# Experts' rows by plain scatters to rows of token and choice, added up when combining

## The diff under test

`parts` replaces `x2sum`: one row for each token and choice, 16384 rows of 512. Layer 0's attention writes zeros to it in 128 stores; the experts' scatters write to it without adding and leave out unused slots, and each waits only for the scatter that used its buffer before. `combine` loads eight rows a token and the row of `x1`, and adds them on VectorE. `route` no longer stores `x2sum` and loads weights for later stages. The ternary weights are made at the start of `experts`. The tail's product is float32 over 64 rows, the two halves of the slots on the two halves of TensorE's rows.

```diff
+                def fill(n):
+                    sp.dma_start(t["parts"].rearrange("(p m) h -> p m h", p=P)[:, n, :], zeros[:]).then_inc(zero_out, 16)
+                sp.wait_ge(zero_ready, 1)
                 for u in range(1, NU):
-                    sp.wait_ge(s_full, 2 * PER * u)
+                    for n in range(FILLS):
+                        sp.wait_ge(s_full, 2 * PER * (u - 1) + 2 * PER * (n + 1) // FILLS)
+                        fill((u - 1) * FILLS + n)
...
                 def store(n):
                     sp.dma_start(t["x1"][n * P:(n + 1) * P, 0:H], x1[n % 4][:]).then_inc(x1_out[n % 4], 16)
-                    sp.dma_start(t["x2sum"][n * P:(n + 1) * P, :], x1[n % 4][:]).then_inc(x1_out[n % 4], 16)
...
+                    if 3 <= n < 3 + len(loads_ahead):
+                        dst, src = loads_ahead[n - 3]
+                        sp.dma_start(dst, src).then_inc(ahead_in, 16)
...
                 def scatter(e, b):
-                    if not isinstance(e, int) or e >= 1:
-                        pool.wait_ge(y_out[1 - b], visits(e, b) * (16 * CT) + 16 * CT * b)
+                    if not isinstance(e, int) or e >= 2:
+                        pool.wait_ge(y_out[b], visits(e, b) * (16 * CT))
...
-                        pool.indirect_dma_start(t["x2sum"], bass.IndirectOffsetOnAxis(ap=to[b][:, c:c + 1], axis=0), y[b][:, c, :], None,
-                                                compute_op=ALU.add).then_inc(y_out[b], 16)
+                        pool.indirect_dma_start(t["parts"], bass.IndirectOffsetOnAxis(ap=to[b][:, c:c + 1], axis=0), y[b][:, c, :], None,
+                                                bounds_check=S * TOPK - 1, oob_is_err=False).then_inc(y_out[b], 16)
...
-                pe.wait_ge(const, 2)
+                pe.wait_ge(const, 3)
+                pe.wait_ge(quant, 1)
+                pe.matmul(ps_y[:, 0, 0:1], ones[:], mass[:], start=True, stop=True).then_inc(quant_mm, 1)
+                pe.wait_ge(quant, QUANT_OPS)
...
+                pe.wait_ge(quant, QUANT_OPS + 1)
...
                         pe.matmul(ps_y[:, c, :], hid[b][:, slots], dn[b][:, 0, :], start=True, stop=False)
-                        pe.matmul(ps_y[:, c, :], split[b][:, slots], dn_high[b][:], start=False, stop=False)
-                        mm = pe.matmul(ps_y[:, c, :], split[b][:, slots], dn_low[b][:], start=False, stop=True)
+                    for c, rows in enumerate((slice(0, IB), slice(P - IB, P))):
+                        mm = pe.matmul(ps_y[:, c, :], tail[b][rows, :], dn[b][rows, 1, :], start=False, stop=True)
...
-                    for half in (slice(0, IB), slice(P - IB, P)):
-                        act.activation(dn_high[b][half, :], dn[b][0:IB, 1, :], ACT.Copy).then_inc(dn_high_ready, 1)
+                    act.activation(dn[b][P - IB:P, 1, :], dn[b][0:IB, 1, :], ACT.Copy).then_inc(dn_twice, 1)
...
-                def split_weights(e, b):
-                    dve.wait_ge(dn_high_ready, 2 * e + 2)
-                    for half in (slice(0, IB), slice(P - IB, P)):
-                        dve.tensor_tensor(dn_low[b][half, :], dn[b][0:IB, 1, :], f32(dn_high[b][0:IB, :]), ALU.subtract).then_inc(dn_low_ready, 1)
...
-                    sp.dma_start(z[n % 8][:], token_tile(t["x2sum"], n)).then_inc(z_in[n % 8], 16)
+                    sp.dma_start(part[n % RING][:], t["parts"].rearrange("(p i k) h -> p i k h", p=P, k=TOPK)[:, n, :, :]).then_inc(part_in[n % RING], 16)
+                    sp.dma_start(x1[n % RING][:], t["x1"][n * P:(n + 1) * P, 0:H]).then_inc(part_in[n % RING], 16)
...
-                        dve.wait_ge(z_in[n % 8], 16 * (n // 8 + 1))
-                        v = c.mark(dve.bn_stats(stats[b][:], z[n % 8][:]))
+                        p = part[n % RING]
+                        dve.wait_ge(part_in[n % RING], 32 * (n // RING + 1))
+                        if n >= 4:
+                            dve.wait_ge(x2_ready, n - 3)
+                        done(dve.tensor_tensor(p[:, 0:4, :], p[:, 0:4, :], p[:, 4:8, :], ALU.add))
+                        done(dve.tensor_tensor(p[:, 0:2, :], p[:, 0:2, :], p[:, 2:4, :], ALU.add))
+                        done(dve.tensor_tensor(p[:, 0, :], p[:, 0, :], p[:, 1, :], ALU.add))
+                        dve.tensor_tensor(z[n % 4][:], p[:, 0, :], x1[n % RING][:], ALU.add).then_inc(summed, 1)
+                        dve.wait_ge(summed, n + 1)
+                        v = c.mark(dve.bn_stats(stats[b][:], z[n % 4][:]))
```

More of the change, by code:

```diff
@@ L290, in attention0 @@
         bv = ph.sb("bv", [P, H])
+        zeros = ph.sb("zeros", [P, H])
         raw, den = both[:, 0, :], both[:, 1, :]
@@ L317, in attention0 @@
         ctx_ready, ctx_out = ph.sem("ctx_ready"), ph.sem("ctx_out")
-        NCONST = 8
+        zero_ready, zero_out = ph.sem("zero_ready"), ph.sem("zero_out")
+        NCONST, FILLS = 8, 8
         def item(n):
@@ L461, in _ @@
                         put_shift(u + 1)
+                for n in range((NU - 1) * FILLS, TOPK * NT):
+                    fill(n)
                 put_context(NU - 1)
                 sp.wait_ge(ctx_out, 16 * NU)
+                sp.wait_ge(zero_out, 16 * TOPK * NT)
             @block.tensor
@@ L701, in divide @@
                     dve.reciprocal(rden[:, at], den[:, at]).then_inc(rden_ready, 1)
+                dve.memset(zeros[:], 0.0).then_inc(zero_ready, 1)
                 for n in range(PAIRS * NQ):
@@ L1121, in route @@
         weight = [ph.sb(f"weight{b}", [P, PAIR, E]) for b in range(2)]
-        dump = ph.sb("dump", [P, CAP // P, H])
+        choice = ph.sb("choice", [P, PAIR * TOPK])
         unused = ph.sb("unused", [P, E])
-        spare = ph.sb("spare", [P, CAP // P])
+        which = ph.sb("which", [P, E])
+        which_int = ph.sb("which_int", [P, E], U32)
+        tile_int = ph.sb("tile_int", [P, E], U32)
+        tile_of = ph.sb("tile_of", [P, E])
         chosen = ph.sb("chosen", [P, NT, E], BF16)
@@ L1172, in store_weights @@
                                  weight[r % 2][:]).then_inc(weight_out[r % 2], 16)
+                loads_ahead = [(ahead["wf"][:].rearrange("p (c o) -> p c o", c=HC), t["wffn"].rearrange("(c p) o -> p c o", p=P)),
+                               (ahead["beta"][:], t["beta"]), (ahead["row"][:], t["bffn"].partition_broadcast(P)),
+                               (ahead["wv"][:], t["wv1"].rearrange("(c p) o -> p c o", p=P)), (ahead["bv"][:], t["bv1"].partition_broadcast(P)),
+                               (ahead["wq"][:], t["wq1"].rearrange("(c p) o -> p c o", p=P)), (ahead["wk"][:], t["wk1"].rearrange("(c p) o -> p c o", p=P)),
+                               (ahead["bq"][:], t["bq1"]), (ahead["bk"][:], t["bk1"]), (ahead["cs"][:], t["rope1"])]
                 sp.dma_start(wo[:], t["wo0"].rearrange("(c p) o -> p c o", p=P)).then_inc(wo_in, 16)
@@ L1386, in places @@
                     dve.tensor_scalar(valued[b][:, :, 0, :], hit[:], row[:, 0:1], None, ALU.mult).then_inc(hot_ready, 1)
-                    for i in range(PAIR):
-                        ks = slice(i * TOPK, (i + 1) * TOPK)
-                        dve.tensor_scalar(valued[b][:, ks, 1, :], hit[:, ks, :], float(2 * r + i - NT), None, ALU.mult).then_inc(hot_ready, 1)
+                    dve.scalar_tensor_tensor(valued[b][:, :, 1, :], choice[:].unsqueeze(2).to_broadcast([P, PAIR * TOPK, E]),
+                                             float(TOPK * (2 * r - NT)), hit[:], ALU.add, ALU.mult).then_inc(hot_ready, 1)
                     dve.wait_ge(c_full, r + 1)
@@ L1420, in _, with experts @@
                 for h in range(2):
[L1421 to L1427, removed]
+                    done(dve.tensor_scalar(which[:], ps_s[h][:, 1, :], float(TOPK * NT), None, ALU.add))
+                    done(dve.tensor_copy(which_int[:], which[:]))
+                    done(dve.tensor_scalar(tile_int[:], which_int[:], 3, None, ALU.logical_shift_right))
+                    c.mark(dve.tensor_scalar(unused[:], ps_s[h][:, 1, :], 0.0, float(S * TOPK), ALU.is_equal, ALU.mult))
+                    done(dve.tensor_copy(tile_of[:], tile_int[:]))
+                    done(dve.scalar_tensor_tensor(which[:], ps_s[h][:, 0, :], float(TOPK * NT), which[:], ALU.mult, ALU.add))
+                    c.mark(dve.scalar_tensor_tensor(token_of[:, :, h], tile_of[:], float(P), ps_s[h][:, 0, :], ALU.mult, ALU.add))
+                    done(dve.tensor_tensor(part_of[:, :, h], which[:], unused[:], ALU.add))
+def experts(nc, t, token_of, part_of, ahead, last):
     IA, IB = P, INTER - P
     CT = CAP // P
-    tokens = token_of[:].rearrange("p e c -> p (e c)")
+    QUANT_OPS = 10
+    tokens, parts = token_of[:].rearrange("p e c -> p (e c)"), part_of[:].rearrange("p e c -> p (e c)")
     with ExitStack() as stack:
@@ L1436, in experts @@
         dn = [ph.sb(f"dn{b}", [P, 2, H]) for b in range(2)]
[L1439 to L1442, removed]
+        tail = [ph.sb(f"tail{b}", [P, P]) for b in range(2)]
         at = [ph.sb(f"at{b}", [P, CT], U32) for b in range(2)]
```

(108 more changed lines are left out.)

71 lines of the change are left out of this document (24 added, 47 removed).

## The program it belongs to

```python
probs = jax.nn.softmax(x @ router_weight.T, axis=-1)
topw, topi = jax.lax.top_k(probs, 8)
topw = topw / jnp.sum(topw, axis=-1, keepdims=True)
pos = ...                                    # place of (token, choice) in its expert
xe = jnp.zeros((E, C, H), x.dtype).at[flat_e, pos].set(x_rep, mode='drop')
g, u = jnp.split(jnp.einsum('ech,ehf->ecf', xe, gate_up_proj), 2, axis=-1)
ye = jnp.einsum('eci,eih->ech', jax.nn.silu(g) * u, down_proj)
y_flat = jnp.where((pos < C)[:, None], ye[flat_e, jnp.minimum(pos, C - 1)], 0.0)
y = jnp.sum(y_flat.reshape(-1, 8, H) * topw.reshape(-1, 8)[..., None], axis=1)
x = _layernorm(x + y)
```

## Baseline

| what | us |
|---|---|
| time, median of 3 runs (lowest, highest) | 2767.21 (2762.82, 2775.09) |
| profiled execution, its own time | 2765.82 |
| span of the profile | 2764.0 |
| TensorE busy | 2458.4 (89%) |
| VectorE busy | 1742.6 (63%) |
| ScalarE busy | 1190.4 (43%) |
| GpSimd busy | 1642.8 (59%) |

### Its profile

One profiled execution on the slowest core, in us unless ns is written; L12 is line 12 of the kernel. 1 busy time (PEld: TensorE's weight loads), 2 busy tenths in 40 slices (PEclk: granted clock), 3 DMA queues, 4 the chain that ended last, 5 costly groups with the idle time before them and its releaser, 6 DMA issues. The chain is left out here.

```text
span 2764.0 us, 42240 instructions
## 1 busy us (share of the span) xinstructions
PE 2458.4 (89%) x16082; PEld 1264.2 (46%) x16082; DVE 1742.6 (63%) x2574; ACT 1190.4 (43%) x1549; POOL 1642.8 (59%) x711
## 2 busy tenths in 40 slices
PE   8899999999999999867699999999595788888888
PEld 3344444444444444335577777777352222222244
DVE  5767677766776777149555444444266877777457
ACT  1105555555555555624133333333221465556633
POOL 1006999988988989831256656565136376458633
PEclk9999999999999999989699999999797999999998
DMA  6523435343543343553399999999711000000032
GB/s 224 192 58 82 93 83 124 82 96 83 125 107 87 85 92 66 115 170 124 114 254 255 244 242 248 239 252 246 209 68 39 16 9 19 11 13 5 9 111 84
DMA packets 160680, 330.08 MB, mean 119 GB/s; under 512 B 19728, under 2 KB 72592, under 8 KB 151056
## 3 DMA queue, kind: packets, MB, share of 16 engines
q0 software_dynamic: 39696, 145.77, 24.7%
q1 hardware_dynamic: 120832, 182.17, 20.3%
HBM read 180.30 MB, written 79.17 MB: 94 GB/s over the span
## 5 line engine op out<-in xcount | busy, mean ns | idle before, releaser
L677 DVE TENSOR_REDUCE at_top<-at_pair 128x2 f32<-128x1024 f32 x512 | 622.4, 1221 | 270.4 <-PE at_pair L511 270.4
L369 POOL TENSOR_TENSOR at_acc<-at_acc,at_prob 128x2048 f32<-128x2048 f32 x155 | 721.1, 4652 | 101.7 <-DMA at_prob<-at_prob 78.5
L615 ACT ACTIVATE at_prob<-at_pair 128x1024 f32<-128x1024 f32 x512 | 523.2, 1026 | 490.6 <-PE at_pair L533 467.7
L533 PE MATMUL at_pair<-at_q,at_k 64*128 64x512 f32 x2048 | 416.2, 486 | 0.0
L1005 DVE TENSOR_REDUCE at_top<-at_pair 128x2 f32<-128x1024 f32 (+3 forms) x320 | 329.9, 1060 | 115.2 <-PE at_pair L895 58.8
L981 ACT ACTIVATE at_prob<-at_pair 128x1024 f32<-128x1024 f32 (+3 forms) x320 | 281.2, 896 | 216.5 <-PE at_pair L882 116.1
L511 PE MATMUL at_pair<-at_k,at_q 64*128 64x512 f32 x2048 | 342.7, 416 | 12.8 <-issue 8.4
L1539 PE MATMUL ex_ps_g<-ex_xeT,ex_gu 128*128 128x256 f32 x1536 | 346.3, 382 | 0.0
L1509 POOL DMA_INDIRECT mid_x2sum<-ex_y,ex_to x128 | 206.1, 1610 | 210.5 <-issue 158.2
L1539 PEld LDWEIGHTS ex_ps_g<-ex_xeT,ex_gu 128*128 128x128 f32 x1536 | 290.0, 192 | 37.7
L547 PE MATMUL at_ps_v<-at_prob,v 128*32 128x512 f32 x2048 | 274.1, 607 | 2.6 <-ACT at_both L621 2.6
(11 more groups left out here) (238 smaller groups left out, 3200.8 us busy)
## 6 DMA issues: line engine op xcount, KB each, us to landing
at_prob<-at_prob POOLq DMA_DIRECT2D x65, 1024.0 KB, 7.4
ex_gu<-in_gate_up SPq DMA_DIRECT2D x64, 768.0 KB, 6.1
mid_qk<-at_k SPq DMA_DIRECT2D x64, 256.0 KB
ex_dn<-in_down SPq DMA_DIRECT2D x64, 256.0 KB, 4.4
at_k<-mid_qk SPq DMA_DIRECT2D x8, 1024.0 KB, 8.4
at_q<-mid_qk SPq DMA_DIRECT2D x32, 256.0 KB, 6.5
at_q<-mid_qk SPq DMA_DIRECT2D x128, 64.0 KB, 5.6
mid_ctx<-at_ctx SPq DMA_DIRECT2D x32, 256.0 KB, 2.3
```

The costliest lines, as they stand in the source:

```text
L369: pool.tensor_tensor(acc[u % 2][:], acc[u % 2][:], prob[s % NP][:], ALU.add).then_inc(pool_done, 1)
L533: mm = pe.matmul(to[:, r, :], k[g % 2][p][at, kt * P:(kt + 1) * P], q[u % 3][p][o][at, :], start=False, stop=(o == 1))
L615: act.activation(prob[s % NP][:, 2 * p:2 * p + 2, :], bank("score", 2 * s + p)[:], ACT.Exp, scale=D ** -0.5).then_inc(exp_done, 1)
L677: dve.reduce_max(top[u % 2][:, 2 * p:2 * p + 2, j, part], bank("top", n)[:], AX).then_inc(top_done, 1)
```

## Forecast, written ahead of the run

It took experts as bound by TensorE with DMA close behind, and combining as becoming bound by VectorE. Terms -28 - 5 + 24 + 30 + 8 + 2 = +31 us, shaded to +23, gave 2790 us, range 2745 to 2830.

## Measured

The edit cost 2.0% of the run time.

The kernel after takes 2822.93 us (median of 4 runs, 2820.15 to 2826.39) beside 2768.39 us for the kernel before (4 runs): ratio 1.0197, 95% interval 1.0181 to 1.0213. It is slower by 54.5 us, against a forecast of about 23 us.

A forecast was written before the change was run, and what follows sets the result against it.

The forecast's parts named there:

- Combining's additions: Combining: four additions a tile, 4.7 us a tile, 75 us for 16 tiles on VectorE; stage about 30 us longer.
- the loads run beneath the additions: Combining: loads of 2.4 MB a tile at 400 GB/s need 6 us a tile and are hidden under VectorE's work.
- The zeros at about 2 us: Layer 0's attention: writing 33.5 MB of zeros at a DMA share of 0.42 costs about 2 us.
- The old scatters' cost of 28 us: Experts: without the read half of each scatter, most transposes' waits for gathered rows go, saving about 28 us.
- The tail's product at +24 us: Experts: four one-pass products, 0.92 us, become two float32 products of two passes, 1.3 us; +24 us over 64 experts.
- The 5 us at the experts' end: End of the experts' stage: one scatter no longer waits for the one before, saving about 5 us.
- The shading of 8 us: Whole kernel: the sum of +31 us was lowered to +23, since relieved DMA engines may give more.
- The ternary weights at +8 us: Start of the experts' stage: making the ternary weights holds up the first expert by about 8 us.
- Routing at 0: Routing: the prediction's sum has no term for this stage.

## Review

### Why the prediction was right or wrong

The forecast said slower by about 23 us, 2790 us in a range of 2745 to 2830; measured were 2822.9 us, slower by 54.5. The direction held, the size did not. The main cause of the loss is in the combining stage, where VectorE now adds eight rows a token before a tile can be normed: the stretch from the first to the last tile's statistics grew by 41.3 us. The second is the writing of 33.5 MB of zeros during layer 0's attention, 21.1 us.

The terms of the forecast beside what the two traces show (in us; the last column adds up to 54.1, the difference of the spans):

| term | forecast | measured |
|---|---|---|
| writing zeros in attention | +2 | +21.1 |
| routing | 0 | +8.7 |
| ternary weights before the first expert | +8 | +5.9 |
| experts, first to last transpose (scatters -28, tail product +24) | -4 | -16.6 |
| last transpose to combining's first load | -5 | -9.8 |
| combining, first load to last rotation | +30 | +48.2 |
| layer 1's attention and the end | 0 | -3.4 |
| taken off for relieved DMA engines | -8 | |

The steps that failed are the size of two terms, the zeros (19 us short) and combining (18 us short), and routing, which was put at nothing (8.7 us). That the experts' stage gained 13 us more than its terms hid a part of it.

**Combining's additions: the mechanism was right, the term of 30 us too small.** The forecast put 75 us of additions on 61 us of VectorE's old work, 136 us in all, and left 28 us for filling and draining. From the first addition to the last rotation VectorE was busy 147.7 us (123.16 + 24.58 in the stretches below). Less the additions that is 61.3 us, so the old work was right, and the additions were 86.4 us and not 75:

```profile
L1880 DVE TENSOR_TENSOR cb_part<-cb_part 128x2048 f32<-128x2048 f32 x16 | 36.5, 2281 | 20.7 <-DMA cb_x<-mid_x 20.5
L1881 DVE TENSOR_TENSOR cb_part<-cb_part 128x1024 f32<-128x1024 f32 x16 | 25.7, 1605 | 0.5
...
L1882 DVE TENSOR_TENSOR cb_part<-cb_part 128x512 f32<-128x512 f32 x16 | 13.1, 819 | 0.6
...
L1883 DVE TENSOR_TENSOR cb_z<-cb_part,cb_x 128x512 f32<-128x512 f32 x16 | 11.1, 692 | 0.5
```

(VectorE's groups of the kernel after: busy, mean ns, idle before.) At their medians, 2276, 1225, 693 and 692 ns, the additions of a tile take 4.9 us and those of 16 tiles 78 us, close to the forecast. The other 8 us are four additions of 64 that each took 2.0 us longer, three of 1024 elements (3.25 us) and one of 512 (2.72 us). Just these four began while GpSimd's product for the rotations (with the sine) was running; additions that were under way when such a product began kept their length. Two of the four (start, duration; in brackets the idle time before):

```profile
2043.60 3.00 POOL L1776 TENSOR_TENSOR cb_by_sin<-cb_ab,ahead_cs 128x1024 f32<-128x1024 f32 x1 [62.65 <-ACT cb_ab L1854]
2044.43 2.72 DVE L1882 TENSOR_TENSOR cb_part<-cb_part 128x512 f32<-128x512 f32 x1
...
2050.28 2.72 POOL L1776 TENSOR_TENSOR cb_by_sin<-cb_ab,ahead_cs 128x1024 f32<-128x1024 f32 x1 [3.68 <-ACT cb_ab L1854]
2050.83 3.25 DVE L1881 TENSOR_TENSOR cb_part<-cb_part 128x1024 f32<-128x1024 f32 x1
```

No run moved GpSimd's product away, so that it is the cause is read from the trace and not shown by a run. The Trainium skill, in "VectorE: DVE Perf Modes", section "The TRN2 errata", gives a float32 addition of two tensors as (N + 151) / 0.96 ns, which is 2291 ns for 2048 elements and 691 ns for 512. The trace agrees, with a median of 2276 ns and 692 ns.

The rest of what combining took beyond its term is mostly the first tile: 8.1 us pass from its load to its first addition, where 2.8 us passed from the first load to the first statistics before.

Where the additions fall matters too. VectorE's busy time in the head of the stage, from the first data to the last tile's statistics, and behind it, in the kernel before:

```profile
1973.80:2055.50 81.70, 66.22 (x250) 40.75 (x250) 46.71 (x103) 26.67 (x47) 15.78 (x6) 0.88 0.51 186
2055.50:2101.60 46.10, 38.47 (x112) 20.13 (x112) 25.02 (x33) 10.48 (x17) 17.63 (x6) 0.91 0.12 36
```

and in the kernel after:

```profile
1988.40:2116.40 128.00, 71.70 (x248) 45.62 (x248) 123.16 (x156) 27.21 (x47) 19.19 (x6) 0.75 0.82 323
2116.40:2159.10 42.70, 35.05 (x104) 18.61 (x104) 24.58 (x31) 10.38 (x17) 17.83 (x6) 0.90 0.12 39
```

(start and end, length, then busy time of TensorE, weight loads, VectorE, ScalarE and GpSimd, granted clock, DMA share, GB/s). All additions fall into the head: 46.7 us of VectorE before, less some 8 us of ternary work that moved away, plus 86.4 us of additions make 125 us, and the head became 128 us. The idle 21 us of the part behind the last tile (46.1 less 25.0) could take none of them; the head's own idle time shrank from 35.0 to 4.8 us, so there was little room left in it.

**That the loads run beneath the additions: right, with less room than told.** With one row of eight loaded from the fourth tile on, the stretch from first to last statistics took the same 122.3 us. With all rows loaded and the folding additions left out it took 101.5 us, against 81.0 before the change, and the kernel 2799.2 us. So the loads by themselves would already have cost 20 of the 41 us, and without the folding additions 24 us of the 54.5 came back.

**The zeros at about 2 us: wrong by a factor of ten.** This is the largest miss of a term, and the step was to take a mean DMA share of 0.42 for room. With the zeros alone put into the kernel before it took 21.5 us more; with an eighth of the bytes at the same places, 4.1 us. An average share did not tell how long single transfers would take with others between them: attention's own additions by DMA were already waited for (78.5 us by GpSimd, 95.5 with the zeros), and ScalarE's waits behind them rose from 18.3 to 50.3 us. The Trainium skill, in "DMA: Bandwidth & Descriptors", section "Issuing engines are not separate DMA queues", says that transfers of all issuing engines run on the same 16 DMA engines and interleave; the traces agree, as stores issued by SyncE delayed additions issued by GpSimd: their longest landing went from 11.2 to 12.8 us.

**The old scatters' cost of 28 us: nearly the right size, with an incomplete cause.** The forecast put it down to the read half of the adding scatters. In the kernel after with the old split tail put back, first to last transpose took 539.9 us, 34 us less than the 573.9 us of the kernel before. Adding scatters put back into that, without the wait of one expert for the one before: 539.8 us, at a DMA share of 0.99. The wait put back without the adding: 539.7 us. Only both together cost something, 24 us (564.1 us). The other 10 us of the 34 stay open. (Each of these three was measured once.) With both, the next scatters go out only when two adding ones have been issued and have landed, 8.9 us later in that run and up to 10.6 us in the kernel before, where TensorE needs 8.69 us an expert; and the gathers stand behind them on GpSimd. A full DMA engine was no bound here, a serial loop through it was.

**The tail's product at +24 us: right in kind, too large.** With the split form put back the stage was 17.4 us shorter and the kernel 14.1 us faster. The four passes over 64 rows took 1.06 us (1695.25 to 1696.31 us) where 1.3 were expected and the split form was put at 0.92; TensorE's time for an expert went from 8.69 to 8.98 us. So the product itself is half of those 0.29 us; all products with the down weights went from 2.65 us (1701.83 to 1704.48 us with the split form) to 2.87 us (from 1693.44 us), and the transposes behind them take the rest. The Trainium skill, in "TensorEngine Tiling (Array Packing)", section "Key Properties", says that different tiles of the array can work in parallel; the trace agrees in part, since four full-height passes of the same width took 1.81 us just before.

**The 5 us at the experts' end: there, and used up again.** The forecast took 5 us off because the last scatters no longer wait for each other. Combining's first load did come sooner, 31.7 us after the last transpose where it was 41.5. But the first tile then needs 8.1 us to arrive, where it needed 2.8, and 5.0 us of additions before its statistics, so that from the last transpose to those the change is +0.5 us.

**The shading of 8 us: no term stood behind it.** The forecast was moved from 31 to 23 us because relieved DMA engines might give more. The experts' stage did give more, 16.6 us where its terms made 4, but the zeros, routing and combining took far more beyond theirs.

**The ternary weights at +8 us: 5.9 us measured. Routing at 0: +8.7 us.** The forecast left routing out, without a reason. Its new float32 operation with a broadcast operand takes 1218 ns a round where two of 288 ns stood, 5.1 us over 8 rounds on an engine that is busy 105.2 of 119 us there (1225 to 1344 us before); the rest of the 8.7 us was not tried. Nor were the 3.4 us that layer 1's attention and the end gained.

### What to carry to other kernels

Count added work in the part of a stage where it must run, up to the point that the rest waits for; idle time behind that point cannot take it. Count the arrival of the first, now larger, tile as well. A stage with a low mean DMA share is not free room for bulk stores if something in it waits for single transfers: look first at who waits for a DMA already. And when an adding scatter looks expensive, look for the serial wait around it: dropping the wait, or the adding, each gave back the whole 24 us that the two cost together.

### What the runs showed of the hardware

- DMA engines at a share of 0.99 over 500 us, moving 251 GB/s, about half of it scattered rows, did not hold TensorE up at all, as long as nothing in the loop waited for a landing; the gathers' median landing was 6.3 us instead of the 3.9 us with plain scatters, hidden because they are issued ahead of their use.
- A plain scatter of 128 rows kept GpSimd busy for 1.0 us and landed after 2.8 us; one that adds took 1.6 and 5.2 us (medians).
- Eight rows of 2 KB each, contiguous per partition, arrived at 416 GB/s.
- A folding addition on VectorE that began while GpSimd's product with the sine was running took 2.0 us longer, four times of four; one already under way did not.
